# A new order of all work, six low halves on VectorE instead of GpSimd, and six instead of nine sums straight from PSUM

**Trace summary.** The page is one execution under the profiler, slowest core; times in us unless marked ns, Lnnn a source line. Parts: engine busy times, 40 slices in busy tenths (PEclk is TensorE's granted clock), DMA queues, the critical chain, the costliest instruction groups (busy, mean ns, idle before and its releaser), DMA issues.

```text
span 615.2 us, 7580 instructions
## 1 busy us (share of the span) xinstructions
PE 525.0 (85%) x2339; PEld 236.5 (38%) x2339; DVE 496.3 (81%) x1717; ACT 232.1 (38%) x345; POOL 151.2 (25%) x123
## 2 busy tenths in 40 slices
PE   1778859986879999999999999979995999496980
PEld 1533224432434444344444444433442344142440
DVE  6867699778976455679999748998899999968895
ACT  2737984592324666651121253363311000013100
POOL 0000002634216531000233440003043018026300
PEclk9999879997979999999999999998999899698995
DMA  8940020033536973000000130002324400013651
GB/s 279 412 122 2 1 69 0 2 71 71 174 65 138 227 171 150 1 2 1 1 1 1 25 71 2 1 1 33 63 48 141 121 1 1 1 25 70 95 177 50
DMA packets 74411, 44.38 MB, mean 72 GB/s; under 512 B 65290, under 2 KB 65290, under 8 KB 74364
## 3 DMA queue, kind: packets, MB, share of 16 engines
q1 hardware_dynamic: 74364, 43.85, 27.6%
HBM read 25.21 MB, written 2.77 MB: 45 GB/s over the span
## 4 chain that ended last, share of the span: by engine, by line
DVE 31%; PE 19%; DVEq 4%; issue 4%; ACT 0%; ACTq 0%
DVE work L898 7%; PE bank L1416 6%; PE bank L1418 6%; PE bank L1417 6%; DVEq L1300 4%; DVE ust L1227 3%; DVE work L903 3%; DVE mx L1167 2%; DVE xT L1301 1%; DVE tops L1257 1%; DVE small L1389 1%; DVE work L1261 1%; DVE prob L1301 1%; DVE feat L1407 1%; DVE feat L1376 1%
## 5 line engine op out<-in xcount | busy, mean ns | idle before, releaser
L1416 PE MATMUL bank<-rhs,attT 128*128 128x512 f16 (+3 forms) x121 | 47.9, 396 | 14.5 <-issue 8.6
L1416 PE MATMUL bank<-feat,attT 128*128 128x512 f16 (+3 forms) x121 | 47.9, 396 | 11.2 <-issue 10.7
L653 POOL TENSOR_TENSOR feat<-feat,copy 128x512 f32<-128x512 f32 x15 | 22.1, 1474 | 138.3 <-ACTq L690 138.3
L1416 PE MATMUL bank<-mix,adj 128*128 128x512 f16 (+3 forms) x121 | 47.0, 388 | 8.1 <-DVEq L1380 8.1
L688 ACT ACTIVATE copy<-bank,rinv 128x512 f32<-128x512 f32 x19 | 13.0, 686 | 104.7 <-PE bank L1418 101.3
L1417 PE MATMUL bank<-feat,attT 128*128 128x512 f16 (+3 forms) x121 | 47.8, 395 | 0.0
L1417 PE MATMUL bank<-rhs,attT 128*128 128x512 f16 (+3 forms) x121 | 47.8, 395 | 0.0
L1418 PE MATMUL bank<-feat,attT 128*128 128x512 f16 (+3 forms) x121 | 47.7, 394 | 0.0
L1418 PE MATMUL bank<-rhs,attT 128*128 128x512 f16 (+3 forms) x121 | 47.5, 392 | 0.0
L1418 PE MATMUL bank<-mix,adj 128*128 128x512 f16 (+3 forms) x121 | 46.9, 387 | 0.0
L1417 PE MATMUL bank<-mix,adj 128*128 128x512 f16 (+3 forms) x121 | 46.8, 387 | 0.0
(11 more groups left out here) (295 smaller groups left out, 1195.9 us busy)
## 6 DMA issues: line engine op xcount, KB each, us to landing
prob<-adj_t SPq DMA_DIRECT2D x10, 677.0 KB, 4.9
adj<-adj SPq DMA_DIRECT2D x9, 677.0 KB, 16.3
ust<-u SPq DMA_DIRECT2D x4, 1024.0 KB, 8.9
out<-feat SPq DMA_DIRECT2D x10, 256.0 KB
rhs<-x SPq DMA_DIRECT2D x2, 1024.0 KB, 6.7
ua<-x SPq DMA_DIRECT2D x4, 256.0 KB, 4.1
kq<-x SPq DMA_DIRECT2D x4, 256.0 KB, 4.3
mix<-adj SPq DMA_DIRECT2D x1, 677.0 KB, 18.7
```

What stands on the lines that cost most here:

```text
L653: nc.gpsimd.tensor_tensor(out=feat[:, t, :], in0=feat[:, t, :], in1=copy32[:, n % RING, :], op=ALU.add).then_inc(split, 1)
L1416: nc.tensor.matmul(dst, l_hi, r_hi, start=first, stop=False)
```

**Starting point.**

| | before |
|---|---|
| time, median of 3 runs | 619.58 us (619.49 to 620.15) |
| time of the profiled execution | 617.0 us |
| its span | 615.2 us |
| TensorE (PE) busy | 525.0 us, 85% |
| VectorE (DVE) busy | 496.3 us, 81% |
| ScalarE (ACT) busy | 232.1 us, 38% |
| GpSimd (POOL) busy | 151.2 us, 25% |
| chain that ended last | DVE 31%, PE 19%, DVEq 4%, issue 4% |
| mean granted clock of TensorE | 0.944 of full |

**Computes.**

```python
def _adj_from_feats(Xa, W1, W2, W3):
    Q = Xa @ W1                                   # 512 -> 64
    K = Xa @ W3
    logits = Q @ W2 @ K.T / TAU                   # 1354 x 1354
    order = jnp.argsort(-logits, axis=1)
    vals = jnp.take_along_axis(logits, order, axis=1)
    probs = jax.nn.softmax(vals, axis=1)
    csum = jnp.cumsum(probs, axis=1)
    k_i = jnp.sum(csum < P_TOP, axis=1) + 1       # P_TOP = 0.9
    keep = jnp.arange(n)[None, :] < k_i[:, None]
    ...
    return jax.nn.softmax(masked, axis=1)

h = relu(layernorm(x))
R = (adj + I) / rowsum(adj + I)
Z, Xf, Xa = 0, h, h
for s in range(2):
    A = _adj_from_feats(Xa, W1, W2, W3)
    Xf = R @ Xf
    Xa = A @ Xa
    Z = Z + (Xf @ U1s[s] + Xa @ U2s[s])
Y = h + Z
out = x + layernorm(Y) * gamma + beta
```

**Modification.**

`VECTOR_LOWS` names six low halves (step 0: tiles 2, 4, 5, 7; step 1: tiles 1, 3) that VectorE now subtracts instead of GpSimd. `DIRECT` loses `attend` 1,8 and 1,9 and `spread` 0,6, which become a ScalarE copy and a GpSimd addition. All of `schedule()` is reordered; the amount of matmuls, searches, transposes and loads stays. The lists, and the stretches of the order around the first attention rows of step 0, around `spread` 0,10, around `cut_low` 1,3 and at the end:

```diff
--- before.py
+++ after.py
@@ -93,9 +93,9 @@
     return t % 2
 
 
-VECTOR_LOWS = []
-DIRECT = [('attend', 1, 0), ('attend', 1, 1), ('attend', 1, 2), ('attend', 1, 6), ('attend', 1, 8), ('attend', 1, 9),
-    ('spread', 0, 6), ('spread', 0, 10), ('spread', 1, 6)]
+VECTOR_LOWS = [(0, 2), (0, 4), (0, 5), (0, 7), (1, 1), (1, 3)]
+DIRECT = [('attend', 1, 0), ('attend', 1, 1), ('attend', 1, 2), ('attend', 1, 6), ('spread', 0, 10),
+    ('spread', 1, 6)]
 
 
...
-    yield from [('low', 'into', 9), ('cut', 0, 2), ('into', 10, 1), ('exp', 0, 10), ('cut_low', 0, 1)]
-    yield from [('attend', 0, 0, 0), ('attend', 0, 0, 1), ('low', 'into', 10), ('cut_low', 0, 2), ('cut', 0, 3)]
-    yield from [('trim', 0, 4), ('guess', 0, 1), ('attend', 0, 0, 2), ('attend', 0, 1, 0), ('round', 0, 1, 0)]
-    yield from [('round', 0, 1, 1), ('load', 2), ('round', 0, 1, 2), ('attend', 0, 1, 1), ('turn', 0)]
-    yield from [('attend', 0, 1, 2), ('low', 'turn', 0), ('load', 3), ('load', 4), ('round', 0, 1, 3), ('cut', 0, 4)]
-    yield from [('window', 0, 1), ('attend', 0, 2, 0), ('cut_low', 0, 3), ('cut_low', 0, 4), ('attend', 0, 2, 1)]
-    yield from [('turn', 1), ('attend', 0, 2, 2), ('found', 0, 1), ('identity', 2), ('adj', 2), ('low', 'turn', 1)]
...
-    yield from [('trim', 1, 1), ('cut_low', 1, 0), ('spread', 0, 8), ('cut', 1, 1), ('cut_low', 1, 1), ('exp', 1, 4)]
-    yield from [('logits', 1, 5), ('tops', 1, 5), ('mix', 8), ('spread', 0, 9), ('trim', 1, 2), ('spread', 0, 10)]
...
-    yield from [('attend', 1, 1, 1), ('cut', 1, 2), ('trim', 1, 4), ('cut_low', 1, 2), ('attend', 1, 1, 2)]
-    yield from [('cut', 1, 3), ('cut_low', 1, 3), ('exp', 1, 8), ('exp', 1, 9), ('tops', 1, 10), ('exp', 1, 10)]
...
-    yield from [('store', 1), ('norm', 0), ('attend', 1, 8, 0), ('attend', 1, 8, 1), ('attend', 1, 8, 2)]
-    yield from [('attend', 1, 9, 0), ('attend', 1, 9, 1), ('store', 2), ('attend', 1, 9, 2), ('attend', 1, 10, 0)]
-    yield from [('attend', 1, 10, 1), ('attend', 1, 10, 2), ('store', 3), ('norm', 1), ('norm', 2), ('norm', 3)]
...
+    yield from [('low', 'into', 9), ('cut', 0, 2), ('into', 10, 1), ('exp', 0, 9), ('exp', 0, 10), ('cut_low', 0, 1)]
+    yield from [('cut_low', 0, 2), ('attend', 0, 0, 0), ('low', 'into', 10), ('attend', 0, 0, 1), ('attend', 0, 0, 2)]
+    yield from [('cut', 0, 3), ('trim', 0, 4), ('load', 2), ('guess', 0, 1), ('round', 0, 1, 0), ('attend', 0, 1, 0)]
+    yield from [('round', 0, 1, 1), ('round', 0, 1, 2), ('attend', 0, 1, 1), ('turn', 0), ('attend', 0, 1, 2)]
+    yield from [('load', 3), ('round', 0, 1, 3), ('low', 'turn', 0), ('window', 0, 1), ('cut', 0, 4)]
+    yield from [('attend', 0, 2, 0), ('attend', 0, 2, 1), ('turn', 1), ('attend', 0, 2, 2), ('low', 'turn', 1)]
+    yield from [('cut_low', 0, 3), ('cut_low', 0, 4), ('found', 0, 1), ('attend', 0, 3, 0), ('identity', 2)]
...
+    yield from [('cut_low', 1, 0), ('cut', 1, 1), ('spread', 0, 8), ('cut_low', 1, 1), ('exp', 1, 4)]
+    yield from [('logits', 1, 5), ('tops', 1, 5), ('spread', 0, 9), ('trim', 1, 2), ('mix', 8), ('spread', 0, 10)]
...
+    yield from [('cut_low', 1, 3), ('tops', 1, 10), ('attend', 1, 2, 0), ('exp', 1, 8), ('trim', 1, 5), ('exp', 1, 9)]
...
+    yield from [('store', 1), ('attend', 1, 8, 0), ('attend', 1, 8, 1), ('norm', 0), ('attend', 1, 8, 2)]
+    yield from [('store', 2), ('attend', 1, 9, 0), ('attend', 1, 9, 1), ('attend', 1, 9, 2), ('attend', 1, 10, 0)]
+    yield from [('attend', 1, 10, 1), ('attend', 1, 10, 2), ('norm', 1), ('norm', 2), ('store', 3), ('norm', 3)]
...
```

More of the change, by code:

```diff
@@ L105, in schedule @@
     yield from [('relu', 6), ('ht', 5), ('relu', 7), ('ht', 6), ('relu', 8), ('ht', 7), ('relu', 9), ('ht', 8)]
[L106 to L124, removed]
@@ L125, in schedule @@
-    yield from [('exp', 0, 9), ('logits', 0, 10), ('cut_low', 0, 0), ('tops', 0, 10), ('cut', 0, 1)]
-    yield from [('low', 'into', 9), ('cut', 0, 2), ('into', 10, 1), ('exp', 0, 10), ('cut_low', 0, 1)]
-    yield from [('attend', 0, 0, 0), ('attend', 0, 0, 1), ('low', 'into', 10), ('cut_low', 0, 2), ('cut', 0, 3)]
-    yield from [('trim', 0, 4), ('guess', 0, 1), ('attend', 0, 0, 2), ('attend', 0, 1, 0), ('round', 0, 1, 0)]
-    yield from [('round', 0, 1, 1), ('load', 2), ('round', 0, 1, 2), ('attend', 0, 1, 1), ('turn', 0)]
@@ L130, in schedule @@
-    yield from [('attend', 0, 1, 2), ('low', 'turn', 0), ('load', 3), ('load', 4), ('round', 0, 1, 3), ('cut', 0, 4)]
-    yield from [('window', 0, 1), ('attend', 0, 2, 0), ('cut_low', 0, 3), ('cut_low', 0, 4), ('attend', 0, 2, 1)]
-    yield from [('turn', 1), ('attend', 0, 2, 2), ('found', 0, 1), ('identity', 2), ('adj', 2), ('low', 'turn', 1)]
-    yield from [('attend', 0, 3, 0), ('attend', 0, 3, 1), ('turn', 2), ('trim', 0, 5), ('cut', 0, 5)]
-    yield from [('cut_low', 0, 5), ('attend', 0, 3, 2), ('low', 'turn', 2), ('attend', 0, 4, 0), ('attend', 0, 4, 1)]
@@ L165, in schedule @@
-    yield from [('low', 'carry', 3), ('logits', 1, 6), ('tops', 1, 6), ('carry', 4, 1), ('carry', 5, 0)]
-    yield from [('low', 'carry', 4), ('carry', 5, 1), ('carry', 6, 0), ('low', 'carry', 5), ('logits', 1, 7)]
-    yield from [('carry', 6, 1), ('carry', 7, 0), ('low', 'carry', 6), ('carry', 7, 1), ('carry', 8, 0)]
-    yield from [('low', 'carry', 7), ('carry', 8, 1), ('carry', 9, 0), ('narrow', 1, 1, 0), ('low', 'carry', 8)]
-    yield from [('carry', 9, 1), ('carry', 10, 0), ('low', 'carry', 9), ('tops', 1, 7), ('carry', 10, 1)]
@@ L170, in schedule @@
-    yield from [('low', 'carry', 10), ('exp', 1, 6), ('window', 1, 1), ('spread', 1, 0), ('logits', 1, 8)]
-    yield from [('logits', 1, 9), ('attend', 1, 0, 0), ('tops', 1, 8), ('found', 1, 1), ('exp', 1, 7)]
-    yield from [('attend', 1, 0, 1), ('tops', 1, 9), ('logits', 1, 10), ('attend', 1, 0, 2), ('attend', 1, 1, 0)]
-    yield from [('attend', 1, 1, 1), ('cut', 1, 2), ('trim', 1, 4), ('cut_low', 1, 2), ('attend', 1, 1, 2)]
-    yield from [('cut', 1, 3), ('cut_low', 1, 3), ('exp', 1, 8), ('exp', 1, 9), ('tops', 1, 10), ('exp', 1, 10)]
@@ L175, in schedule @@
-    yield from [('trim', 1, 5), ('attend', 1, 2, 0), ('guess', 1, 2), ('attend', 1, 2, 1), ('attend', 1, 2, 2)]
-    yield from [('attend', 1, 3, 0), ('cut', 1, 4), ('attend', 1, 3, 1), ('attend', 1, 3, 2), ('cut_low', 1, 4)]
-    yield from [('spread', 1, 1), ('spread', 1, 2), ('attend', 1, 4, 0), ('attend', 1, 4, 1), ('cut', 1, 5)]
-    yield from [('attend', 1, 4, 2), ('round', 1, 2, 0), ('again', 0), ('again', 1), ('round', 1, 2, 1), ('again', 2)]
-    yield from [('again', 3), ('again', 4), ('again', 5), ('cut_low', 1, 5), ('attend', 1, 5, 0), ('attend', 1, 5, 1)]
@@ L180, in schedule @@
-    yield from [('again', 6), ('round', 1, 2, 2), ('again', 7), ('attend', 1, 5, 2), ('again', 8), ('spread', 1, 3)]
-    yield from [('again', 9), ('spread', 1, 4), ('capture', 1, 2), ('narrow', 1, 2, 0), ('window', 1, 2)]
-    yield from [('spread', 1, 5), ('spread', 1, 6), ('residual', range(0, 11)), ('again', 10), ('spread', 1, 7)]
-    yield from [('found', 1, 2), ('gamma_beta',), ('spread', 1, 8), ('trim', 1, 6), ('trim', 1, 7), ('cut', 1, 6)]
-    yield from [('cut', 1, 7), ('trim', 1, 8), ('trim', 1, 9), ('trim', 1, 10), ('cut_low', 1, 6), ('cut_low', 1, 7)]
@@ L185, in schedule @@
-    yield from [('spread', 1, 9), ('spread', 1, 10), ('cut', 1, 8), ('cut_low', 1, 8), ('cut', 1, 9)]
-    yield from [('attend', 1, 6, 0), ('attend', 1, 6, 1), ('cut_low', 1, 9), ('cut', 1, 10), ('cut_low', 1, 10)]
+    yield from [('relu', 10), ('ht', 9), ('weights', 0), ('ht', 10), ('kq', 0, 0), ('kq', 0, 1), ('qk', 0, 0)]
+    yield from [('qk', 0, 1), ('qk', 0, 2), ('kq', 0, 2), ('logits', 0, 0), ('tops', 0, 0), ('exp', 0, 0)]
+    yield from [('logits', 0, 1), ('first', 0), ('first', 1), ('logits', 0, 2), ('tops', 0, 1), ('natural', 0)]
@@ new lines, in schedule @@
+    yield from [('exp', 0, 1), ('first', 2), ('natural', 1), ('tops', 0, 2), ('exp', 0, 2), ('natural', 2)]
+    yield from [('logits', 0, 3), ('tops', 0, 3), ('logits', 0, 4), ('natural', 3), ('natural', 4), ('tops', 0, 4)]
+    yield from [('exp', 0, 3), ('first', 3), ('natural', 5), ('logits', 0, 5), ('exp', 0, 4), ('tops', 0, 5)]
+    yield from [('guess', 0, 0), ('first', 4), ('logits', 0, 6), ('round', 0, 0, 0), ('round', 0, 0, 1)]
+    yield from [('exp', 0, 5), ('tops', 0, 6), ('weights', 1), ('natural', 6), ('natural', 7), ('natural', 8)]
@@ new lines, in schedule @@
+    yield from [('round', 0, 0, 2), ('natural', 9), ('natural', 10), ('first', 5), ('round', 0, 0, 3)]
+    yield from [('window', 0, 0), ('found', 0, 0), ('first', 6), ('trim', 0, 0), ('feat', 0), ('first', 7)]
+    yield from [('first', 8), ('first', 9), ('feat', 1), ('feat', 2), ('feat', 3), ('first', 10), ('into', 0, 0)]
+    yield from [('into', 0, 1), ('into', 1, 0), ('low', 'into', 0), ('into', 1, 1), ('into', 2, 0)]
+    yield from [('low', 'into', 1), ('into', 2, 1), ('into', 3, 0), ('low', 'into', 2), ('trim', 0, 1), ('exp', 0, 6)]
@@ new lines, in schedule @@
```

(69 more changed lines are left out.)

**Effect.** New time over old: 0.9914, so faster.

The changed kernel took 613.41 us (median; 611.06 to 615.96) against 619.45 us of the kernel before (616.79 to 620.18) on the same chips. The ratio is 0.9914, 95% interval 0.9895 to 0.9933: by this ratio 5.3 us faster (the two medians lie 6.0 us apart), where 2.3 us were forecast. The profiled execution took 611.74 us with a span of 609.7 us, 5.5 us less than the span of before.

A forecast was written before the change was run, and what follows sets the result against it. TensorE's chain of waits was to bound the kernel up to about 368 us, VectorE's from there to the end. Plus 1.8, less 2.1, less 1 to 3 us gave about 2.3 us off: 617.3 us, range 610 to 624 us.

The forecast's parts named there:

- VectorE's time for one low half: VectorE's subtraction of 1354 columns: an estimated 1.8 us, from 0.686 us for 512 columns; GpSimd took 3.07 us.
- the two sums at the end: Attend 1,8 and 1,9 leave VectorE, so the norm of tiles 6 and 7 begins at 589.85, not 591.99 us: minus 2.1 us.
- the rest of the reordering in step 1 leaves VectorE's work the same: Step 1, apart from the low halves and the end's sums: the new order leaves VectorE's work unchanged; no gain was counted.
- Each of the six comes 1.3 us sooner: The six low halves moved from GpSimd to VectorE: each comes 1.3 us sooner and costs VectorE 1.8 us.
- TensorE's gaps between 140 and 180 us shrink by 1 to 3 us: First stage: step 0's four low halves and the new order shrink TensorE's gaps, 1 to 3 us with the returning clock.
- No gap of TensorE after 180 us: TensorE carries the chain of waits up to about 368 us and has no gap left after 180 us.
- Low half 1,3 costs VectorE's full stage 1.8 us: Step 1, where VectorE sets the end and its stage is full: subtracting low half 1,3 adds 1.8 us.
- The rival, VectorE standing in front of a low half: VectorE waits at 0,4 or 1,3 for ScalarE's late high half; TensorE gaps some 5 us: 624 us; slower over 0.2%: 0.32.

**Why the prediction was right in direction and short by more than half.**

It forecast 617.3 us; 613.4 us were measured, inside the range of 610 to 624 us. Of its terms two came close, VectorE's time for one low half and the two sums at the end, and the largest part of the gain was in none of them.

- **The main cause, missed: GpSimd's additions stretched VectorE's last threshold search, and the change moved them apart.** The prediction said "the rest of the reordering in step 1 leaves VectorE's work the same". The number of instructions did stay (263 in the stretch from the last group's full sums to the end of its window), but their durations did not: 81.66 us before, 78.04 us after. In the kernel before, eleven additions of the residual on GpSimd ran from 510.5 to 523 us against VectorE's mask and five comparisons, which took 7.7 us; in the changed kernel they began 3.6 us later, and the same instructions took 2.0 us, against 2.9 us lost on three later sums. With those additions alone held back in the old kernel, nothing left out, it was 2.6 us faster (ratio 0.9958, 0.9930 to 0.9985). So about half of the 5.3 us is shown to be this one collision; the traces put 3.6 us on that stretch.
- **"Each of the six comes 1.3 us sooner", said of the low halves: wrong for the one that mattered most.** Low half 1,3 had been written on GpSimd by 420.9 us. VectorE, which takes its work in the order of the list, wrote it at 437.6 us, and TensorE stood 4.9 us for it. VectorE's own chain of waits ran on there, so the gap cost nothing directly; it made TensorE, and behind it the additions, late enough to miss the comparisons. That is luck, and no step of the prediction. It is read from the traces: with low half 1,3 on VectorE the additions start 145.2 and 147.0 us behind the end of the product with the adjacency in step 0 (`spread` 0,10), with it on GpSimd in the same new order 140.3 us.
- **Low halves sooner, so TensorE's gaps between 140 and 180 us shrink by 1 to 3 us: wrong.** Those gaps were 5.5 and 5.3 us before and 5.4 and 5.3 us after, and the first stage (from the first attention row to the first base product) took 0.7 us longer. The traces show what TensorE waited for: row 1's low half was written by 138.3 us in the kernel before, but its transposition was issued at 144.98 us, as in the DMA queue it stands behind that of row 2's high half, whose buffer row 0 gives free at 143.5 us. It landed at 148.9 us, and TensorE began at 149.0. In the changed kernel it was written at 136.3 us and issued at 145.50. The second gap is row 3's low half behind row 4's high one: written by 146.3 us, issued at 168.18. Both orders have this, and no faster subtraction shortens it; a kernel with only this order changed was not run. Still the low halves were worth 3.4 us: with all six back on GpSimd in the new order the kernel took 617.3 us. In its trace the two gaps were as long as ever, but two more, of 1.2 and 1.0 us, stood at 192 and 208 us, the first stage was 1.9 us longer, and the collision had returned (17.1 us of stretching for 12.4). With the additions then held back it took 614.1 us, so most of what the low halves are worth goes through that collision. And VectorE had them for nothing in the first stage: it took over four subtractions of 1.57 us and was busy for 77.8 us where it had been 77.9, as its stretched time there fell from 10.3 to 4.0 us.
- **No gap of TensorE after 180 us: nearly.** In both kernels it has three more before 250 us, 2.6 us in sum.
- **Low half 1,3 costs VectorE's full stage 1.8 us: nearly right as a duration.** It took 1.57 us, and the stretch that holds it (369 to 447 us) was as long as before (78.5 and 78.3 us), as instructions stretched there by GpSimd were 2.0 us less. The prediction counted the work that VectorE takes over and not the stretching that GpSimd then no longer causes.
- **Two sums off VectorE at the end, 2.1 us: right in size, wrong as a term by itself.** From the last trim to the norm of tiles 6 and 7 the changed kernel took 17.8 us and the kernel before 19.9. But the same move alone in the old order gave nothing (ratio 0.9995), as GpSimd's work then lay against the first norm and stretched two tiny instructions to 1.73 and 1.19 us. With the DMA order of the changed kernel's end added, in which row 6's low half is not held behind row 7's high half, the two together gave 1.6 us (ratio 0.9974, 0.9954 to 0.9994).
- **The rival, VectorE standing in front of a low half, did not happen:** it waited 2.1 us in sum for ScalarE's high halves. TensorE did get a gap of about the 5 us that the rival named, the one at 441 us, but where VectorE set the pace.

What is not settled: the three small edits (additions held back, sums moved, DMA order of the end) gave 3.8 us in the old order. The other 1.5 us lie within the intervals. The traces point to the last two norms: all four kernels in the new order end 40.9 to 41.3 us behind the last trim and have no stretched instruction there, all six in the old order end 42.9 to 44.5 us behind it, and the copy with the three edits had 2.2 us of stretched instructions there. No run tested this alone.

**What to carry to other kernels.**

Where VectorE and GpSimd both run on SBUF, read VectorE's durations and not only its waits: an instruction of 5 columns that takes 0.9 us is a wait that the profile counts as busy. When VectorE sets the end, put GpSimd's bulk work against instructions that it was not seen to stretch (here MAX8, MATCH_REPLACE8, BN_STATS) or behind a semaphore, and price a move off GpSimd by the stretching that it ends as well. Ask also when an engine that takes its work in order will come to what is moved onto it, and not only how long it takes: a low half faster by half came 17 us later. A low half can be written long before its transposition is issued, so look at the DMA queue's order before speeding up what feeds it. After a full reordering, a gain from such a phase can go with the next small shift; a wait that fixes the phase brought 2.6 and 2.4 us in the two orders tried here.
